# A three-layer perceptron on one core: four turns of the ring in pieces of two tiles, with the ring's last two entries handled singly

**Profile.** One profiled execution on the slowest core, in us unless ns is written; L12 is line 12 of the kernel. 1 busy time (PEld: TensorE's weight loads), 2 busy tenths in 40 slices (PEclk: granted clock), 3 DMA queues, 4 the chain that ended last, 5 costly groups with the idle time before them and its releaser, 6 DMA issues.

```text
span 99.8 us, 1486 instructions
## 1 busy us (share of the span) xinstructions
PE 95.7 (96%) x416; PEld 71.5 (72%) x416; DVE 70.5 (71%) x175; ACT 77.9 (78%) x113; POOL 0.2 (0%) x4
## 2 busy tenths in 40 slices
PE   5999999999999999999999999999999999999971
PEld 1348887777777777777777778777788888888830
DVE  1147767887777777787777777788798688688741
ACT  5158878988888888898888888898899899899820
POOL 0000000000000000000000000000000000000000
PEclk9999999999999999999999999999999999999999
DMA  2999999999999999999999999999999999998000
GB/s 37 408 439 425 410 439 421 421 425 425 417 432 417 421 425 417 428 436 421 421 425 417 425 436 417 421 421 415 419 419 421 414 419 416 421 421 331 0 3 7
DMA packets 5482, 37.81 MB, mean 379 GB/s; under 512 B 740, under 2 KB 744, under 8 KB 2536
## 3 DMA queue, kind: packets, MB, share of 16 engines
q1 hardware_dynamic: 5480, 37.79, 91.3%
HBM read 37.79 MB, written 0.00 MB: 379 GB/s over the span
## 4 chain that ended last, share of the span: by engine, by line
PE 90%; DMA 5%; DVE 1%; ACT 1%; issue 0%; SPq 0%; ACTq 0%
PE h_ps L208 89%; DMA landing<-xw 5%; PE h_ps L219 1%; ACT h L348 1%; DVE x_r L263 0%; SPq L148 0%; PE y_ps L226 0%; DVE h L309 0%; DVE y L313 0%; ACTq L347 0%
## 5 line engine op out<-in xcount | busy, mean ns | idle before, releaser
L208 PE MATMUL h_ps<-x_r,w_lo 128*128 128x512 f32 x192 | 75.9, 395 | 0.1
L208 PE MATMUL h_ps<-x_r,w_hi 128*128 128x512 f32 x192 | 75.3, 392 | 0.0
L263 DVE CAST x_r<-landing 128x512 fp32r<-128x512 f32 x96 | 37.5, 423 | 18.3 <-DMA landing<-xw 14.0
L333 ACT ACTIVATE low_copy<-landing 128x1536 bf16<-128x1536 uint16 (+1 forms) x36 | 47.7, 1325 | 0.0
L208 PEld LDWEIGHTS h_ps<-x_r,w_lo 128*128 128x128 f32 x192 | 36.1, 188 | 15.1 <-DVE x_r L263 4.6
L208 PEld LDWEIGHTS h_ps<-x_r,w_hi 128*128 128x128 f32 x192 | 36.2, 189 | 5.3
L331 ACT ACTIVATE w_hi<-landing 128x768 fp32r<-128x768 f32 (+1 forms) x36 | 28.0, 777 | 14.7 <-DMA landing<-xw 12.8
L266 DVE TENSOR_TENSOR w_lo<-landing,w_hi 128x256 fp32r<-128x256 f32 x72 | 35.7, 510 | 2.8
L333 ACT ACTIVATION_READ_ACCUMULATOR low_copy<-landing x36 | 6.7, 187 | 0.0
L199 PE MATMUL h_ps<-zeros 128*128 128x512 bf16 x10 | 4.5, 634 | 0.0
L199 PEld LDWEIGHTS h_ps<-zeros 128*128 128x128 bf16 x10 | 1.5, 151 | 2.8 <-issue 2.8
(11 more groups left out here) (13 smaller groups left out, 2.0 us busy)
## 6 DMA issues: line engine op xcount, KB each, us to landing
landing<-xw SPq DMA_DIRECT2D x23, 1152.0 KB, 5.5
landing<-late_xw SPq DMA_DIRECT2D x11, 768.0 KB, 6.6
landing<-xw SPq DMA_DIRECT2D x1, 896.0 KB, 4.9
landing<-late_xw SPq DMA_DIRECT2D x1, 640.0 KB, 6.0
landing<-xw SPq DMA_DIRECT2D x1, 384.0 KB, 3.2
held<-consts SPq DMA_DIRECT2D x1, 36.0 KB, 5.8
out<-y SPq DMA_DIRECT2D x1, 2.0 KB
```

What stands on the lines that cost most here:

```text
L208: last = nc.tensor.matmul(h1_ps[:, m, :], w[:, at + m * P:at + (m + 1) * P], x, start=False, stop=False, skip_group_check=True)
L263: return nc.vector.tensor_copy(x_of(x_r, e), raw_x(e))
L333: nc.scalar.activation(x_of(low_copy, e, n), low, ACT.Copy, accum_out=low_sums[:, bass.ds(column, 1)]).then_inc(x_checked, n)
```

**Old kernel.**

| what | value |
|---|---|
| median of 3 runs | 101.6 us (101.46 to 101.66) |
| profiled execution, its own time | 101.64 us |
| profiled execution, span of the trace | 99.8 us |
| PE (TensorE) busy | 95.7 us (96%) |
| DVE (VectorE) busy | 70.5 us (71%) |
| ACT (ScalarE) busy | 77.9 us (78%) |
| DMA, bytes moved and mean rate over the span | 37.81 MB, 379 GB/s |
| PE waiting for the cast of x | 4.6 us in 21 waits |

**Reference program.**

```python
# x: 512 x 12288 of zeros and ones, W1: 256 x 12288, W2: 32 x 256, Wout: 1 x 32, all float32
h1 = relu(dot(x, W1.T) + b1)
h2 = relu(dot(h1, W2.T) + b2)
out = dot(h2, Wout.T) + bout
```

**Change tried.**

`LATE_ROUNDS` goes from 2 to 4. SyncE's loop over the early turns is written out, and `free` takes a new argument: how many entries the pieces had that are overwritten. In the first late turn all pieces but the second now wait by `free(..., T)` where they waited by `free_of_early`. In each late turn the last two entries are cast and split one by one; in the very last transfer they also come by two transfers, with a semaphore of their own for the last entry, which GpSimd advances in the turns before.

```diff
-LATE_ROUNDS = 2
+LATE_ROUNDS = 4
...
-            def free(r, e, n):
-                sp.wait_ge(tiles_summed[halves - 1], r * RING + (e + n + LEAD + 1 - RING))
+            def free(r, e, n, had):
+                end = -(-(e + n) // had) * had
+                sp.wait_ge(tiles_summed[halves - 1], r * RING + (end + LEAD + 1 - RING))
...
-            with sp.Fori(1, early) as r:
+            for r in range(1, early):
                 for s in range(slots):
-                    free(r, s * T, T)
+                    free(r, s * T, T, T)
                     load(r, s)
             for k in range(LATE_ROUNDS * late_slots - 1):
                 s = k % late_slots
-                if k < late_slots:
+                if k >= late_slots:
+                    free(early + k // late_slots, s * LATE_T, LATE_T, LATE_T)
+                elif s == 1:
                     free_of_early(s * LATE_T, LATE_T)
                 else:
-                    free(early + k // late_slots, s * LATE_T, LATE_T)
+                    free(early, s * LATE_T, LATE_T, T)
...
-            sp.dma_start(raw[:, (RING - LATE_T) * XW:RING * XW - H1],
-                         late_xw[LATE_ROUNDS * late_slots - 1][:, 0:LATE_T * XW - H1]
+            sp.dma_start(entries(RING - 2), late_xw[LATE_ROUNDS * late_slots - 1][:, 0:XW]
                          ).then_inc(late_landed[late_slots - 1], 16)
+            sp.dma_start(entries(RING - 1)[:, 0:NB], late_xw[LATE_ROUNDS * late_slots - 1][:, XW:XW + NB]
+                         ).then_inc(last_entry_landed, 16)
...
+            def take_last(r):
+                e = RING - 2
+                dve.wait_ge(late_landed[late_slots - 1], r * 16 + 16 * (1 - early))
+                round_x(e).then_inc(tiles_ready, 1)
+                dve.wait_ge(late_w_hi_ready[late_slots - 1], r + (1 - early))
+                rest_of_w(e, 1)
+                dve.wait_ge(last_entry_landed, r * 16 + 16 * (1 - early))
+                round_x(e + 1).then_inc(tiles_ready, 1)
+                dve.wait_ge(last_entry_hi_ready, r + (1 - early))
+                rest_of_w(e + 1, 1)
...
+        @block.gpsimd
+        def _(pool):
+            for k in range(1, LATE_ROUNDS):
+                pool.wait_ge(late_landed[late_slots - 1], 16 * k)
+                pool.sem_inc(last_entry_landed, 16)
...
             def take_late(r, s):
                 act.wait_ge(late_landed[s], r * 16 + 16 * (1 - early))
-                split_and_check(s * LATE_T, LATE_T, late_w_hi_ready[s],
-                                r * late_slots + (s - early * (late_slots - slots)))
+                if s < late_slots - 1:
+                    split(s * LATE_T, LATE_T, late_w_hi_ready[s])
+                else:
+                    split(RING - 2, 1, late_w_hi_ready[s])
+                    act.wait_ge(last_entry_landed, r * 16 + 16 * (1 - early))
+                    split(RING - 1, 1, last_entry_hi_ready)
+                check(s * LATE_T, LATE_T, r * late_slots + (s - early * (late_slots - slots)))
```

More of the change, by code:

```diff
@@ L84, in bass_three_layer_mlp @@
         late_landed = [sem(f"late_landed{s}") for s in range(late_slots)]
+        last_entry_landed = sem("last_entry_landed")
         head_landed = sem("head_landed")
@@ L92, in bass_three_layer_mlp @@
         w_hi_ready = [sem(f"w_hi_ready{s}") for s in range(slots)]
+        last_entry_hi_ready = sem("last_entry_hi_ready")
         late_w_hi_ready = [sem(f"late_w_hi_ready{s}") for s in range(late_slots)]
@@ L160, in _ @@
                 s = k % late_slots
-                if k < late_slots:
+                if k >= late_slots:
+                    free(early + k // late_slots, s * LATE_T, LATE_T, LATE_T)
+                elif s == 1:
                     free_of_early(s * LATE_T, LATE_T)
                 else:
-                    free(early + k // late_slots, s * LATE_T, LATE_T)
+                    free(early, s * LATE_T, LATE_T, T)
                 sp.dma_start(entries(s * LATE_T, LATE_T), late_xw[k]).then_inc(late_landed[s], 16)
-            free(rounds - 1, RING - LATE_T, LATE_T)
-            sp.dma_start(raw[:, (RING - LATE_T) * XW:RING * XW - H1],
-                         late_xw[LATE_ROUNDS * late_slots - 1][:, 0:LATE_T * XW - H1]
+            free(rounds - 1, RING - LATE_T, LATE_T, LATE_T)
+            sp.dma_start(entries(RING - 2), late_xw[LATE_ROUNDS * late_slots - 1][:, 0:XW]
                          ).then_inc(late_landed[late_slots - 1], 16)
+            sp.dma_start(entries(RING - 1)[:, 0:NB], late_xw[LATE_ROUNDS * late_slots - 1][:, XW:XW + NB]
+                         ).then_inc(last_entry_landed, 16)
             sp.dma_start(held[:], consts).then_inc(consts_landed, 16)
@@ L297, in _ @@
             with dve.Fori(early, rounds) as r:
-                for s in range(late_slots):
+                for s in range(late_slots - 1):
                     take_late(r, s)
+                take_last(r)
             def last_half(summed, n):
@@ L328, in _, with split, check @@
             nc.scalar.activation(table_warm[:], zeros[:, 0:1], ACT.Relu)
-            def split_and_check(e, n, split, column):
-                nc.scalar.activation(w_of(w_hi, e, n), raw_w(e, n), ACT.Copy).then_inc(split, 1)
+            def split(e, n, ready):
+                nc.scalar.activation(w_of(w_hi, e, n), raw_w(e, n), ACT.Copy).then_inc(ready, 1)
+            def check(e, n, column):
                 low = raw_x(e, n).bitcast(U16).rearrange("p t (c h) -> p t c h", h=2)[:, :, :, 0]
@@ L337, in take @@
                 act.wait_ge(landed[s], r * 16 + 16)
-                split_and_check(s * T, T, w_hi_ready[s], r * slots + s)
+                split(s * T, T, w_hi_ready[s])
+                check(s * T, T, r * slots + s)
             def take_late(r, s):
                 act.wait_ge(late_landed[s], r * 16 + 16 * (1 - early))
-                split_and_check(s * LATE_T, LATE_T, late_w_hi_ready[s],
-                                r * late_slots + (s - early * (late_slots - slots)))
+                if s < late_slots - 1:
[5 more added lines that the diff above has]
+                check(s * LATE_T, LATE_T, r * late_slots + (s - early * (late_slots - slots)))
             def upper_halves(summed, n):
```

**Effect.** About level: a run takes 0.42% more time than it did.

| what | before | after |
|---|---|---|
| executions compared, us | 101.46 to 101.78 | 102.00, 102.11 |
| ratio to before, 95% interval | | 1.0042 (1.0024 to 1.0059) |
| profiled execution: time, span, us | 101.64, 99.8 | 102.11, 100.3 |
| entries 8 and 9 of the last turn land, us | 91.15 | 91.79 |
| last matmul of the first layer starts, us | 95.33 | 95.80 |

The kernel is slower by 0.42%, 0.43 us.

The account below looks back on a forecast made before the run. The landing was taken to bound the kernel under pieces of three, TensorE's backlog the end under two, and the landing again after four late turns. Terms -0.30 + 0.32 + 0.2 gave +0.2 us, so 101.8 us, range 101.3 to 102.3 us.

Parts of the forecast that it names:

- The late issue: First late turn: entries 8 and 9 wait for 14 summed tiles, not 11; a gap of some 0.2 us reaches the end.
- TensorE's backlog: End of the kernel: four late turns use up TensorE's leftover work, so the landing sets the end; 0.30 us gained.
- Small pieces land slower: Late turns: pieces of two land about 0.013 us slower per tile than pieces of three; over 24 tiles 0.32 us lost.
- The strongest way to the other side: Backlog causes the 1.89 us spacing; without it, small pieces land as fast per tile, no gap: 101.3 us; over 0.2% faster: chance 0.22.
- Single casts, written-out list, GpSimd's increments: Single casts of the last two entries, SyncE's written-out list and GpSimd's increments fit into waits: 0 us.

**Why the prediction was right in direction, and where its sum was off.**

The prediction was 101.8 us, slower by 0.2 us; measured was slower by 0.43 us (ratio 1.0042, interval 1.0024 to 1.0059). It summed three terms and put the rest at nothing. The late issue was mis-sized by 0.19 us in the profiled execution (0.04 us in a second one), and TensorE's backlog by 0.13 us; both errors made the forecast too fast.

- **Small pieces land slower: said 0.32 us, measured 0.33 us.** Pieces of three landed every 2.786 us and pieces of two every 1.883 us, 0.929 and 0.942 us a tile, which is 0.31 us over 24 tiles; without a gap the stream took 43.33 us over a stretch for which the kernel before took 43.00 us. The rows ahead of the prediction, rounded to 1.89 us, give 0.945 us a tile, and the 0.013 us it used is the closer value. The strongest way to the other side was that the spacing belonged to TensorE's backlog. With six turns of small pieces in the kernel before, 30 of them in a row landed 1.884 us apart while TensorE waited for each, so that is out.
- **TensorE's backlog (its work left over when a piece lands): said 0.30 us gained, measured 0.17 us.** This is a step that failed, by its reading. The mechanism is as said: before, TensorE was behind at the end, and after, it waits for each piece, from 67.79 us on. But the sum took the 0.78 us from landing to a matmul before, and subtracted 0.48 us from landing to a weight load. Like with like it is 0.78 against 0.54 us, 0.24 us. Another 0.07 us go because the last 15 steps from matmul to matmul take 3.47 us (92.33 to 95.80 us) in place of 3.40 us (91.93 to 95.33 us); 0.05 us of that lie in the first step, which takes 0.28 us. From the landing of entries 8 and 9 of the last turn to the store it is 7.10 us before and 6.93 us after.
- **The late issue: said some 0.2 us, measured 0.39 us in the profiled execution.** Entries 8 and 9 of the first late turn, which now wait for 14 summed tiles instead of 11, were issued 2.09 us ahead of the landing before theirs (said: 2.0 us), and landed 2.27 us after it in place of 1.88 us. In a second profiled execution of the changed kernel the gap was 0.24 us. With only the waits of that turn put back (11 tiles for entries 8 and 9), the median span of the executions compared fell from 100.3 to 100.0 us. By the times on one chip the rule and the handling together cost 0.2 us: the changed kernel took 1.0039 of the time before, and four late turns alone, with no late issue, 1.0020 (0.0006 to 0.0033 above one; the intervals overlap, so the 0.2 us is a middle value).
- **Single casts, written-out list, GpSimd's increments: said 0, and the traces show 0.** With the waits of the first late turn put back and all of this handling kept, the stream took 43.33 us from the last piece of three to entries 8 and 9 of the last turn, as in the kernel before with four turns and nothing else, and the rest to the store took 6.93 against 6.94 us.

The main cause of the outcome is the landing of the stream, which sets the end in the changed kernel: its last piece of two came 0.64 us later, at 91.79 us in place of 91.15 us. Counted from a landing that both kernels share it is 0.69 us: about 0.30 us are the size of the pieces (24 more tiles at 0.013 us each), 0.39 us the gap that the later issue opens in that execution. In the medians on one chip each is about half of 0.44 us: four turns alone, with what TensorE gives back, cost 0.22 us, and the changed kernel 0.22 us more. That the issue is a cause was shown by making it one tile later still: the landing of the last turn's entries 8 and 9 moved by 0.74 us and the kernel from 1.0039 to 1.0121 of the time before. The 0.17 us that TensorE gave back is all that spoke for the change, and taking the last two entries singly added nothing (6.93 against 6.94 us to the store): TensorE starts the last four tiles 0.54 us after the landing of entries 8 and 9 and runs through, and reaches the tile of entry 10 at 94.21 us, when its cast, 0.42 us from 93.14 us on, is done.

The Trainium skill, page "DMA: Bandwidth & Descriptors", section "Anatomy of one DMA — SWDGE (gpsimd) path", gives a fixed part of about 2.0 us per transfer beside the time of its bytes. The transfers here are issued by SyncE and not by GpSimd, and the traces agree roughly: 3.2 us for the 384 KB, 2.3 us beyond the 0.93 us of its data, and 2.1 to 2.5 us as lead plus gap of a piece that was issued late.

Open stays why the same lead of 2.09 us opened a gap of 0.39 us in the changed kernel and none at that piece (0.06 us over the whole stretch) in the changed kernel with two late turns. The same page, section "Why a DMA increments its semaphore by 16 and not by 1", says that the engines which share a transfer finish independently of one another; a part of them running ahead could hide a short gap, but no run here shows the engines one by one. Open is also the loss outside of the trace: two kernels, the changed one with the waits of the first late turn put back (1.0034) and the kernel before with four turns and the wait for 14 tiles but none of the handling (1.0044), took 0.2 to 0.3 us more than their spans explain. The spans of the second were 99.9 to 100.1 us, those of four turns alone had a median of 100.1 us and those of the changed kernel one of 100.3 us. So the wait for 14 tiles without the handling is not shown to cost, in the executions compared, the 0.30 us of gap that its one trace has.

**What to carry to other kernels.**

In a kernel that a stream of transfers bounds, ask of every wait ahead of an issue how long before the landing of the transfer ahead it lets the issue go. Here pieces of three went 2.7 to 2.9 us ahead (5.5 to 5.7 us from issue to landing, less 2.79 us of spacing) without a gap, 2.15 us cost 0.24 us and 1.21 us cost 0.96 us, and the end moved by it. Smaller pieces at the end helped here only as long as TensorE was behind; once its backlog was used up (0.17 us in all), each further small piece only cost its slower landing. When a gain is read as a difference of two distances in a trace, both must end at the same kind of event.

**What the runs showed of the hardware.**

- Loads issued back to back: transfers of 1152 KB (9216 bytes per partition) streamed at 2.786 us, 423 GB/s; those of 768 KB (6144 bytes per partition) at 1.883 us, 418 GB/s.
- Matmuls of 128x512 started every 0.227 us while TensorE was behind (15 steps in 3.40 us). In the changed kernel the step after the wait for a piece took 0.28 us and the 14 after it 0.228 us each (3.19 us), at a granted clock of 1.00 in both.
- Of kernels that differ in a few waits of SyncE, some took 1.8 us and some 2.0 to 2.1 us more than their span, in every execution. Here a difference of 0.2% between two kernels had to be checked against their spans.
